# Another order of the steps on all five queues of a decoder kernel, and one added wait

### What is the reference?

```python
x = _layernorm(x + _L0_attn_ref(x, Wq, Wk, Wv))                      # A: 16 heads of 16
x = _layernorm(x + _L0_xattn_ref(x, ctx_1024, ctx_1024, ...))        # B: 77 keys
x = _layernorm(x + _L0_ffn_ref(x, w_gate, w_up, w_down))             # F: weights and tokens quantized
x = _layernorm(x + _L1_attn_ref(x, qkv_w, qkv_b, proj_w, proj_b))    # C: rotary
x = _layernorm(x + _L1_xattn_ref(ctx_1024, x))                       # W: alignment, 77 rows x 256 columns
x = _layernorm(x + _L1_ffn_ref(x, Wq, bq, ...))                      # D: cosine-like attention, gated heads
# inside the alignment: a recurrence over rows and columns, then a walk back
r = d_ij + jnp.minimum(jnp.minimum(up, left), diag)
choice = jnp.argmin(jnp.stack([cd, cu, cl]))
```

### What was edited?

Each engine's list holds the same characters in another order (TensorE's lists are left out below). Beside it, the alignment's first step on VectorE, which clears a part of the table `cost`, waits for the transfer that reads its first rows (`edges_stored`) when the group is W0.

```diff
--- before.py
+++ after.py
@@ -266,37 +266,37 @@
 TURNS = {
     "ABCD": {
         "pe": (
...
         ),
         "act": (
-            "110032000000000044211113111111335533223222222233233344447766444444555556666655556566677677aaa77777bbaab7aaaacbbabcbbbcda"
-            "dabadaaaabccbabacbbeebbccecbdcbdfffcccddddcccdeecceceegdgddgedddeffddfdffhfeeehfggheggegefgfefhghfhfefhhfhggehgggghhhfgf"
-            "hhhghghhikjiilkjkjiiiilliiiiiijijjjjjjjjjiijmkkkkmmkjjkkkkllknllklkkllllllollmmmmYnnpmYYoomYmmYYmpYYnnYYYYnnmYYYmYYnYYYY"
-            "YYpYnnYnnYmnYYYYYnoooYYYYoYYYYYYmYYYYoYoYYYYnnYoYYYYYYYYYYYYYYYooYYYYYYYYYYYYYYYYYYYoYYpYYpYYppppopppppoorppqZqZZZrqZZqq"
-            "ZZrZsqZZZqZrZZZqqZZsZsZZZtZrstttZZqZZZZZqZZqqqrrZZqrZZZZrrtsZZZZZZZrZrrZZZZZZZZZZZZZZZZZZZZZZZZZrZZZZZZZZZZZZqZZZZZqZZZr"
-            "sssssrrsssssstttstuuuttttttuuvwvvvtwtwvwuuuuuuuuuuvvwvvvuxvvuvvxxxvwwwwxwwwwwvwvwwxxxxxxxxxxxx"
+            "110023000000000044211113111111553333223222222233233444437766444444555556666655556656677677aaa77777bbaab7aaababaccbbbcbda"
+            "aadbaadaaccbbababbbcebeccecbcbddfffcccdddccdcceedcecggdgddeeedddedffddffffheeeghfghgegegefffghhghhhhfffgfggheeefgfghhhgh"
+            "hgghhgihhjkiilkjkiiiiljiliiiiijjijjjjjjjiijmjkkkkmmjkjkkkklnlkllklkkllllollllmmmmnnpYmoommmmYYYnYYmnYYnYnYYYYYYppYYmYYYn"
+            "YYnYnnYnYYYYYYYnYYYYYYYYoYoYmooYYnYYmYooooonYYYYYYYYYYYYnYYYYYYYYYYYYYYYoYYYYYYYpYYpYYYpYpYYYYYpppoppppoorppZqrrqZZqZZZq"
+            "rZqZsZZZtZZZZqqqqZZssZrZZZsZttZZqqZqZZqqZZZZrrqrrZZZrZZZZtsZZqZZZtZZZqrrrrrZZZZZrZZZZZZZZZZZsZZZZZZZZZZZZZsZZZZZZZsZZZZZ"
+            "rZZsZZsssssssttsttuututttttuvuvvwvttwuuvwwuuuuuuuwuvvvvxuvvvvuvxxvxwwwwwxwwwwvwvwxxxxxwxxxxxxx"
         ),
         "dve": (
-            "y1yy0y10000000000z111z0z01044442111211z2333332312X1412533335222242X3XX23354355244454726666777675655544566667465557a77767"
-            "aa66baaaabbb777aacbbabaabdccbaabbacbaaacdbbcbaaecbbbdedeccdccbecdbfdcccddfccecdedefdccddgdfeedddeffefggeddffhgeeefgfghhg"
-            "fheefggffhehghgffghhfgghhghgeghhhghhheffgghhTijkijiikkkiijjillililiiiiijjjjjiijjjjijillllkjjkikkkjmmjmmkkkkkljkknllllkkn"
-            "mnlmmkmmlllloooonlmmmmYnmnnnYYYYppppYoonYYYYYYYYYYYnnnYYYmmYYYYYnYYnYYmYYmoooYYppYYnnYYYYYYYYYoooYYYYYYYYnYYYpoYYYoYppnY"
-            "YYYYYYYYYYYYYYYYYYYYYYYYYYYYYYYYYYYYYYYYYYYYYYmnYYYoYYppppoprooqpprrppqqopqqrZtZZsZZZsZsZtqqqqZZZqZZZZZZtZrqZZZZqZsZZZqZ"
-            "ZsZqtZZZrrrrqZZZZtZrZZZZZZZZrZrZZrZZZrqZZrZZZZZZsssZZqZZZZZZZZZZZZZZZZZZZZZZZZsZZZZZZZZZZZZZZsZZZZZqZZqZqqZrttrZZssZssrs"
-            "rrttutssruusttsssuutttvvwvwwttvvuuuutwtwuttuuuuuvvvvvxuuxxvvvvwwvxuxwwuwuwwwwwvvxxxxvwwxvvwvwwxxxxxwxxuxxxx"
+            "yy11y000000y00000z111zz001044442111121z33333222X1321415333352222243XXX2224555433344754666766777565554466566467555a777767"
+            "6aaab6aab7abb77baacbbaaadccbbaaabbcabaadcbbbcaabbcebddecceeccbbcfdddfcccccddceddefdeccgdddfeedddfefegfgeddffhgeeeggffhhg"
+            "fheeffgghhehggfghffhfgghhgheeghhhfggfhhhggiihhiijTjkkkkijiljiiliYlliiiijijjjjiijjjjijillllkkijjmkkmjjkmmkkkkkljkknllkkll"
+            "nlnnkmmllmmllooomolmmmmnnmnnppppoYYoYnYYYYYYYYYYYYmYYYnYYnmYnnYYYYYnYpYYYYYYpYYYYmYnYYYoYYoYmYYoYYnYYYYoYYYoYYnYnooYoYYp"
+            "YpYYYYYYYYYYYYYYYYYYYYYYYYYYYYYYYYpYYmYYnYYYYpYYYpYpYYpYYopooorpprZrppoqqqpsrrqqtsstZZZZtZZZZZZqZZqZqqZsZqZZZZZZqZqZqZqr"
+            "ZtZrZqZrZZrZZZZrZtZZsZZZZqrZrrrZqZZZZZrZssZZZZsZZZZqZsqZqZqZrZrZZZZZZZZZZZZZrZsZZZZZZZZZZZZZZZZZZZZZZZZZZZZZsZZZZZssstst"
+            "rurttssturuststssututtvvvwwwtvtvuuuutuwtttwuuuuuvvxvxvvxuuvvvvwvwxuuxwwwuvwwwwwvuxxxxvxwwvvwxxxxxvwwwxxxxxx"
         ),
         "pool": (
-            "014256ba37acbcbfdaedcegfdghhefghTijjklliikmjnklnomppomnorpqqsqtrstqsrurstuuvwvvwtxwxxwuvx"
+            "031245b6a7adbcaecdebfdhcgfghefgiThjkkilijlmmjnnklooppmnorpqqstrsqtqsrrtusuvuwvtwwvxxuwvxx"
         ),
         "sp": (
-            "y11320z034X4552776604a215b6c37dTgfecahbdfeghTijklnmijiokjpkllYYYYYYmYYnmYYnrqpoopsZtZZZZZZZZZqurvswtxvuwx"
+            "1y02031z4X4375206764251a5b36c7edhagfdbceifjTgkThlminjipojkklYYYmYlYYYYnYnmYrooqpsptZZZZZZZZZqZurvswtxwuvx"
         ),
     },
 }
@@ -889,7 +889,9 @@
                                 dve.wait_ge(sems["tables_cleared"], ck.at("tables_cleared", ("clear", "K", 0)))
                             if ck.due("columns_placed", ("columns", "K", 0)):
                                 dve.wait_ge(sems["columns_placed"], ck.at("columns_placed", ("columns", "K", 0)))
-                            if g > 0:
+                            if g == 0:
+                                dve.wait_ge(edges_stored, 16)
+                            else:
 
                                 if ck.due("turn_ready", ("back", "W", g - 1, 0)):
                                     dve.wait_ge(sems["turn_ready"], ck.at("turn_ready", ("back", "W", g - 1, 0)))
```

More of the change, by code:

```diff
@@ L268 @@
         "pe": (
[L269 to L276, removed]
+            "110y110000023000000000000000011z10100442444411211113112111111333332221113452533533332233352222224232222X2332332244443455"
@@ new lines @@
+            "54337764746454646467446767745555556555664466656666555566675665577776aaa7776a77777677ababbaaaab7baa7abaa7bbbabaaccabbbacb"
+            "bcbddccbbaaabcdbadccaabdcbcbabaecbbeecccedcedcceddcebcbfffdfddcfdccddcdcceedddefedeccgggedgeeddfeeeddedffffegfdffgfdfhef"
+            "fhegegghfghgfghhgggheefgffhhgghhghhghhhfhhffgggehheefghhhgghfihhggihijhjijkiikkkjillijkllkiiiiiiljiijliiijiijijiijijjjij"
+            "jjjjljjlikjijmkjmjmjmkkkkkkmmkkljkkkkkjllnkllkknklkllnnklllllkmolmllolloomlmmmmlmnnmpmnmponppomommmnnnmnmmnnppnmnnnpnnnm"
@@ L277 @@
+            "nnooonomooonnooooooonpomppnpppppooppppppooppprpoporrpqprqqsqqtrqqtqssqqqqqqsqsrtrqtqrqqqqrrrrrqqrqrrtrssqtsqrrqrrrrrrrss"
+            "sssssstsssssrtssstusttstttsutuuttttttvututwvtvvuwvutwtuuutvwwuuuuuuvuuuuvxwuvvvuuvvvuxvvwvxvvvvuxxwvuwwwvwwwwwxvwwwxwwxv"
+            "wvxwwxxwvwxxxxxxxxxxwxxxxxx"
         ),
         "act": (
-            "110032000000000044211113111111335533223222222233233344447766444444555556666655556566677677aaa77777bbaab7aaaacbbabcbbbcda"
-            "dabadaaaabccbabacbbeebbccecbdcbdfffcccddddcccdeecceceegdgddgedddeffddfdffhfeeehfggheggegefgfefhghfhfefhhfhggehgggghhhfgf"
```

### What did one profiled run look like?

The page is one execution under the profiler, slowest core; times in us unless marked ns, Lnnn a source line. Parts: engine busy times, 40 slices in busy tenths (PEclk is TensorE's granted clock), DMA queues, the critical chain, the costliest instruction groups (busy, mean ns, idle before and its releaser), DMA issues.

```text
span 1084.3 us, 18280 instructions; the slowest of 8 cores (1070.0 to 1084.3 us)
## 1 busy us (share of the span) xinstructions
PE 818.5 (75%) x6858; PEld 496.4 (46%) x6870; DVE 769.8 (71%) x1975; ACT 595.2 (55%) x1350; POOL 225.6 (21%) x265
## 2 busy tenths in 40 slices
PE   0388999998988876588889866448678508897985
PEld 0245555465545543474556533224544304563553
DVE  4268858567868888476755899975498786766672
ACT  1164555676857776136372676384366565455552
POOL 1000000122031210451221310101445001473402
PEclk9799999999899998688999888667877757998995
DMA  3610200113001000200000000001100000100001
GB/s 79 174 69 3 86 21 21 43 56 100 2 2 43 4 9 1 78 10 17 27 27 21 21 6 11 17 1 57 51 6 4 2 1 24 46 1 23 2 1 39
DMA packets 24592, 32.57 MB, mean 30 GB/s; under 512 B 7974, under 2 KB 12830, under 8 KB 24120
## 3 DMA queue, kind: packets, MB, share of 16 engines
q1 hardware_dynamic: 24504, 31.40, 9.7%
HBM read 22.35 MB, written 9.05 MB: 29 GB/s over the span
## 4 chain that ended last, share of the span: by engine, by line
PE 47%; DVE 23%; ACT 19%; issue 3%; SPq 2%; DMA 1%; POOL 1%; POOLq 0%; DVEq 0%; ACTq 0%
PE pj L1227 10%; PE pj L1290 9%; ACT pr L1499 9%; PE pj L1260 8%; DVE mp L1692 7%; PE pj L1216 4%; PE pj L1237 3%; PE pj L1268 2%; PE pj L1367 2%; PE pj L1342 2%; DVE found L978 2%; DVE cost L919 2%; SPq L1185 2%; DVE turn L987 1%; PE pj L1403 1%
## 5 line engine op out<-in xcount | busy, mean ns | idle before, releaser
L1692 DVE TENSOR_REDUCE mp<-pj 128x2 f32<-128x512 f32 (+1 forms) x448 | 264.1, 651 | 68.0 <-PE pj L1342 67.6
L1499 ACT ACTIVATE pr<-pj 128x512 f32<-128x512 f32 (+1 forms) x448 | 230.3, 609 | 87.9 <-PE pj L1268 87.1
L1290 PE MATMUL pj<-pr,v 128*32 128x256 f32 (+1 forms) x1792 | 133.1, 444 | 10.5 <-ACT pr L1499 9.4
L1290 PEld LDWEIGHTS pj<-pr,v 128*32 128x32 f32 (+1 forms) x1792 | 58.5, 125 | 69.5 <-issue 26.5
L1260 PE MATMUL pj<-Cq,Ck 32*128 32x512 f32 x256 | 52.7, 734 | 14.3 <-ACT pr L1499 13.0
L1354 PE MATMUL pj<-ident,mp 128*128 128x128 f32 x128 | 28.5, 310 | 40.3 <-DVE mp L1692 36.0
L1633 POOL TENSOR_TENSOR Arstd<-Ave,power 128x2 f32<-128x2 f32 x8 | 5.6, 701 | 222.6 <-DVE Ave L1765 222.6
L1260 PE MATMUL pj<-Dq,Dk 32*128 32x512 f32 x256 | 50.2, 736 | 1.5 <-ACT pr L1499 1.4
L1601 POOL TENSOR_TENSOR Dnrm<-Dnrm,power 128x32 f32<-128x32 f32 x8 | 43.5, 5437 | 36.1 <-DVE Dnrm L1668 36.1
L1216 PE MATMUL pj<-Ax0T,A_wq 128*128 128x256 f32 x64 | 18.9, 447 | 42.5 <-DMA Ax0T<-in_xT 42.5
L1260 PE MATMUL pj<-Aq,Ak 32*128 32x512 f32 x256 | 49.1, 633 | 0.5 <-ACT pr L1499 0.5
(11 more groups left out here) (306 smaller groups left out, 2003.9 us busy)
## 6 DMA issues: line engine op xcount, KB each, us to landing
Ax0T<-in_xT SPq DMA_DIRECT2D x8, 256.0 KB, 4.2
Ax<-in_x SPq DMA_DIRECT2D x8, 256.0 KB, 4.1
x_A_scratch<-Ax SPq DMA_DIRECT2D x8, 256.0 KB, 3.0
Bx<-x_A_scratch SPq DMA_DIRECT2D x8, 256.0 KB, 3.2
x_B_scratch<-Bx SPq DMA_DIRECT2D x8, 256.0 KB, 2.0
Cx<-x_B_scratch SPq DMA_DIRECT2D x8, 256.0 KB, 3.0
x_C_scratch<-Cqr SPq DMA_DIRECT2D x8, 256.0 KB, 2.0
Dx<-x_C_scratch SPq DMA_DIRECT2D x8, 256.0 KB
```

Of the source, the lines that this page charges most:

```text
L1290: ins = pe.matmul(ck.bank(step)[r:r + VW, at:at + S], vv[s][0:n, i, h, :], probs, start=(i == 0), stop=(i == len(tiles_) - 1), skip_group_ ...
L1499: ck.tell(act.activation(dst, ck.bank(scored + (bank,))[0:n, :], ACT.Exp, scale=HD ** -0.5), "probs_ready", step)
L1692: ins = dve.tensor_reduce(dst, src, AX.X, ALU.max, negate=True)
```

### What were the times without the change?

| | before |
|---|---|
| time, median of 3 runs (lowest to highest) | 1084.86 us (1084.48 to 1086.81) |
| time of the profiled execution | 1086.14 us |
| its span on the slowest core (all cores) | 1084.3 us (1070.0 to 1084.3) |
| mean granted TensorE clock, slowest core (all cores) | 0.868 (0.868 to 0.889) |
| busy on the slowest core: TensorE, VectorE, ScalarE, GpSimd | 818.5, 769.8, 595.2, 225.6 us |
| steps in the lists: TensorE, ScalarE, VectorE, GpSimd, SyncE | 867, 694, 827, 89, 105 |

### Did it help?

Faster: a run takes 6.3% less time than it did.

The new order takes 1016.08 us (median of 4 runs, 1014.14 to 1018.3) against 1084.67 us before (4 runs): ratio 0.937, 95% interval 0.934 to 0.939. The profiled execution took 1017.38 us, with spans of 1002.7 to 1015.5 us.

A forecast was written before the change was run, and what follows sets the result against it. The prediction took no engine as full, with TensorE, VectorE and ScalarE sharing the chain of waits at 47, 23 and 19%. Half of the -13 and +3 us bounds, about -5 us, gave 1080 us, between 1060 and 1096.

The forecast's parts named there:

- what the order is worth: Whole kernel: half of each bound taken for the new order of steps, about -5 us.
- -13 and +3 us: Behind the second alignment: seven fewer ScalarE steps give -13 us if ScalarE sets the tail; two more VectorE steps +3.
- Meetings of VectorE and GpSimd give little directly: Eight residual adds of block C, 1472 ns against 1275 in D: in all 1.6 us, off the chain.
- The alignments and the tail are where the order pays: Weak stretches are the alignments, 620 to 720 and 830 to 930 us, TensorE busy 60.8 and 57.5 us of 100.
- The tail gets shorter because seven fewer ScalarE steps stand behind the alignment, at 1.9 us each: Behind the second alignment: 88 ScalarE steps left instead of 95, -13 us if ScalarE sets the tail.
- Nine more VectorE steps may stretch the second alignment: Strongest way to slower: 57 steps instead of 48, about 0.9 us each, break into the recurrence; time near 1093 us.
- The added wait costs under 1 us: At the alignment's first clear: waiting for one small transfer, issued long before, should cost under 1 us.

### Why was the prediction right in direction and wrong in size?

**The main cause.** With the same operations in another order the engines wait less for each other and for loads: TensorE stands idle 208 us of the span instead of 266, while VectorE and GpSimd are busy as long as before. Undoing the change in parts shows where this comes from. The order of the steps of C, the alignment and D alone took the kernel from 1084.7 to 1049.5 us (35 us, the largest piece). A clean seam between B and C, at which no step of C, the alignment or D stands ahead of any step of the blocks before them, cost 15.3 us when it was put back into the new order (1016.1 to 1031.4). In the old order, the loads of batches 2 and 0 moved ahead of 20 us of constants that only later blocks need gave 11.4 us (1084.7 to 1073.3). These make 62 of the 69 us; the rest is not clear of the spread of the runs: about 1 us for the other order of the first part (A, B, F, the quantized weights and the tables) and some 5 us that the two parts give only together (53.3 us, against 12.8 and 35.1 alone). At the start and at the seam the mechanism is shown too: a load stood behind other transfers on SyncE's queue, and TensorE waited for it, 11.4 us on the slowest core at the start and 10.1 us at the seam. For the 35 us it is in part argued: the new order seems to stagger the batches so that slots come free sooner and loads go out sooner. In the tail, the work behind the second alignment, the loads show this; in the alignments it was not tested.

**The step that failed: what the order is worth.** The prediction counted the steps left behind the second alignment, took -13 and +3 us from them, and halved this to -5 us for the whole kernel. The order of C, the alignment and D alone measured 35 us. For waits on loads at the start and at the seam the prediction had no term, and these measured 11.4 and 15.3 us. Of the 64 us between the forecast of 1080 and the measured 1016, some 30 come from the first (35 less 5) and 27 from the second. That the direction came out right is in part luck, as the -5 us rested on a count that does not set the tail.

**Meetings of VectorE and GpSimd give little directly: right.** (In a meeting an instruction of one takes longer because the other is running.) They were taken as at most 1.6 us. When only the order of C, the alignment and D was changed, the time from the end of B to the end fell by 35.6 us, while VectorE was busy 455.99 and 455.90 us and GpSimd 170.3 and 171.2.

**The alignments and the tail are where the order pays: half right.** They gave 17.0 and 14.1 us when only the order of C, the alignment and D was changed (291.2 to 274.2 and 166.8 to 152.7). But the prediction did not look at the two other places, and both were to be seen before: TensorE waited 11.38 us for the load of batch 0 at the start, and 10.12 us for the first load of C at 450 us (10.0 to 10.5 us on all eight cores):

```profile
450.47 1.12 PE L1237 MATMUL pj<-ident,Cx 128*128 128x128 f32 x4 [10.12 <-DMA Cx<-x_B_scratch]
```

They are worth 11.4 and 15.3 us.

**The tail gets shorter because seven fewer ScalarE steps stand behind the alignment, at 1.9 us each: wrong mechanism.** The step counted list entries as if ScalarE set the tail's pace. With the same instructions left and the old relative order behind the alignment, the tail took 174.3 us on a core, and in the new order 154.9 us; the old kernel, with seven more ScalarE steps left, took 168.3 us on that core. All of the 19.4 us lie ahead of the last batch's load, which waits for an earlier batch to be stored. So the count of ScalarE's steps does not set the tail; when that slot comes free fits all of the difference, though no run moved that load alone.

**Nine more VectorE steps may stretch the second alignment: wrong count, and it did not happen.** The count of 57 steps instead of 48 starts at the alignment's first step, the clear of a part of `cost`. In the new list 17 of them stand between the clear and the first row, where the old list has one; among the rows and the walk back there are 40 instead of 47. From its first row to its end the second alignment took 119.7 us instead of 130.5, its walk back alone 41.0 instead of 50.4.

**The added wait costs under 1 us: right.** The transfer it waits for was issued at 437.4 us, the clear that now waits ran at 464.4 us, right behind VectorE's step before it. No run has the wait alone.

On the seam and the start: the Trainium skill, "DMA: Bandwidth & Descriptors", section "Rules for kernel authors", advises to issue a transfer early and wait for it late. The traces agree: with the seam on the other four queues and only SyncE's list in the new order, C's first load was there before TensorE came to it, and a wait of 10.4 us was gone (1031.4 us became 1016.7 and 1022.2).

**Open.** The 17 us in the two alignments were located by the trace (10 of them are idle time of VectorE, 7 work of VectorE that moved out of them) and not explained further, and no run tells which engine's list carries the 35 us of C, the alignment and D. Why the kernel with the old order behind the second alignment lost 35 us in all (1016.1 to 1050.8), where its tail on core 4 is 19.4 us longer, was not settled: the cores that set its time ran at granted clocks near 0.84 to 0.86.

### What carries over to other kernels?

Where several batches share a few slots, look first at what each load is queued behind. Here SyncE's queue held loads behind a store that wasn't ready (10.4 us of waiting at the seam) and behind constants that nobody needed yet (11.4 us at the start). List every wait of TensorE on a transfer in the trace; here two of them, 11.4 and 10.1 us, pointed at 27 us, and one moved character took 11 of these. Judge an order by when slots come free, not by how many steps stand behind a mark: with seven fewer ScalarE steps left than in the old kernel the tail was once longer, 174.3 us against 168.3 on the same core.

### What did the runs show of the hardware?

The collision of VectorE and GpSimd is large for one instruction, though it decides little here. On the timeline of before:

```profile
467.15 1.81 POOL L1628 TENSOR_TENSOR Cres<-Cx,A_bo 128x512 f32<-128x512 f32 x1
...
467.75 1.50 DVE L782 TENSOR_TENSOR Ck<-Cqk,rope_sin 128x256 f32<-128x256 f32 x1
...
474.43 0.41 DVE L782 TENSOR_TENSOR Ck<-Cqk,rope_sin 128x256 f32<-128x256 f32 x1
```

The same multiply takes 1.50 us beside a GpSimd add that began 0.60 us earlier, ending 0.29 us behind it, and 0.41 us alone. The Trainium skill, "SBUF — State Buffer", section "Who interferes with whom", says that a VectorE instruction with two SBUF inputs contends with a GpSimd instruction that reads SBUF, and that the order of issue decides which of two is blocked; these rows agree.

The clock moved with TensorE's idle time. When only the order of C, the alignment and D was changed, TensorE's busy time from the end of B fell from 461.4 to 452.2 us for nearly the same count of matmuls. Ahead of the first row its granted clock was 0.88 with 30.5 us idle and 0.94 with 27.4; in the first alignment's walk back 0.58 with 23.2 us idle and 0.74 with 18.4. In the rows of the first alignment, where TensorE is busy 63% of the time instead of 69%, it fell from 0.82 to 0.71. So some of the gain is matmuls at a higher clock, and no run here separates it from the shorter waits.
